# Padding the moving rows of a three-product fp16 matmul and reordering the products

### What is the reference?

```python
in_fts = jnp.einsum('ne,he->nh', inlayer2, W1)
logits = adj * ((in_fts @ w2 + b2)[:, None] + (in_fts @ w3 + b3)[None, :])
bias_mat = -1e9 * (1.0 - (adj > 0))
coefs = softmax(leaky_relu(logits, 0.01) + bias_mat, axis=1)
x = layernorm(x + coefs @ x)
# then three more layers: row-normalised diffusion with W, b and relu;
# a Chebyshev sum of 5 orders with theta; adj @ x
```

### Which lines change?

The tile `xh`, which holds the rows of y, gets room for 136 fp32 words in place of 129 for each row tile, so that an fp16 part of a row has 136 places (272 bytes), of which 129 are used. `w1_sb`, a tile of 128 x 256 that is read once at the start, moves into a part of `work`. In `weigh` the second and third product change places.

```diff
+    DX_ROOM = DX + 7
-        xh = sb("xh", [P, T * DX])
+        xh = sb("xh", [P, T * DX_ROOM])
         x3 = xh[:, :].rearrange("p (t d) -> p t d", t=T)
         y_parts = xh[:, :].bitcast(fp16).rearrange("p (t q d) -> p t q d", t=T, q=2)
...
-        w1_sb = sb("w1_sb", [P, 2 * P])
+        w1_sb = work[:, 4 * SPAN:4 * SPAN + 2 * P]
...
-                    y_top = y_parts[:, bass.ds(j, 1), 0, :].rearrange("p a d -> p (a d)")
-                    y_rest = y_parts[:, bass.ds(j, 1), 1, :].rearrange("p a d -> p (a d)")
+                    y_top = y_parts[:, bass.ds(j, 1), 0, 0:DX].rearrange("p a d -> p (a d)")
+                    y_rest = y_parts[:, bass.ds(j, 1), 1, 0:DX].rearrange("p a d -> p (a d)")
...
                     mm(att_acc(c, t), top, y_top, start=(first and t % PER_BANK == 0), stop=False,
                        skip_group_check=True)
-                    mm(att_acc(c, t), top, y_rest, start=False, stop=False, skip_group_check=True)
-                    last = mm(att_acc(c, t), rest, y_top, start=False, stop=False, skip_group_check=True)
+                    mm(att_acc(c, t), rest, y_top, start=False, stop=False, skip_group_check=True)
+                    last = mm(att_acc(c, t), top, y_rest, start=False, stop=False, skip_group_check=True)
```

More of the change, by code:

```diff
@@ L337, in _ @@
         def _(sp):
-            sp.dma_start(w1_sb[:, :], w1).then_inc(weights_in[0], 16)
+            sp.dma_start(w1_sb, w1).then_inc(weights_in[0], 16)
             for c in range(SPANS):
@@ L1277, in _ @@
                                 last = mm(att_acc(1, t), careful_weight[:, t * P:(t + 1) * P],
-                                          x3[:, bass.ds(j, 1), :].rearrange("p a d -> p (a d)"),
+                                          x3[:, bass.ds(j, 1), 0:DX].rearrange("p a d -> p (a d)"),
                                           start=(j0 == 0 and t % PER_BANK == 0), stop=False, skip_group_check=True)
```

### What does the profiler show before the change?

How to read it: one execution, slowest core, us unless ns; L and a number is a source line. 1 busy time by engine, 2 the same in 40 slices (tenths; PEclk the granted TensorE clock), 3 DMA queues, 4 the chain that set the end, 5 groups by cost and what they waited for, 6 DMA issues and landing times.

```text
span 966.7 us, 21831 instructions
## 1 busy us (share of the span) xinstructions
PE 936.3 (97%) x9818; PEld 849.4 (88%) x9818; DVE 432.5 (45%) x996; ACT 147.3 (15%) x409; POOL 59.2 (6%) x95
## 2 busy tenths in 40 slices
PE   7979999997999999999999999999999999999997
PEld 4869999996888888999999999999999999988886
DVE  2979999993456465111112212212123353343233
ACT  4623222242411111000000000000000010000000
POOL 2261432100000000000000000000000000000000
PEclk9979999997999999999999999999999999999999
DMA  9999999930000000000000000000000000000000
GB/s 307 146 116 106 99 106 116 110 57 3 2 1 2 1 1 1 1 1 1 1 1 1 1 2 1 1 1 1 1 1 1 2 1 1 1 12 13 22 23 23
DMA packets 24753, 31.21 MB, mean 32 GB/s; under 512 B 1504, under 2 KB 22496, under 8 KB 24160
## 3 DMA queue, kind: packets, MB, share of 16 engines
q0 software_dynamic: 18416, 20.45, 20.4%
q1 hardware_dynamic: 5968, 9.44, 2.7%
q10 hardware_dynamic: 288, 0.13, 0.1%
HBM read 78.25 MB, written 2.10 MB: 83 GB/s over the span
## 4 chain that ended last, share of the span: by engine, by line
PE 92%; DMA 3%; issue 2%; POOL 2%; DVE 1%; ACT 0%; DVEq 0%; POOLq 0%
PE bank L1381 58%; PE bank L1327 12%; PE bank L1215 6%; PE bank L1213 5%; PE bank L1216 5%; PE bank L1391 3%; DMA work<-x_nodes 3%; PE bank L1290 1%; PE bank L1304 1%; PE bank L1321 1%; POOL adj L414 1%; POOL th L449 0%; PE bank L1259 0%; PE bank L1199 0%; POOL work L421 0%
## 5 line engine op out<-in xcount | busy, mean ns | idle before, releaser
L1381 PE MATMUL bank<-work,adj 128*128 128x256 f16 x5120 | 580.5, 273 | 0.0
L1381 PEld LDWEIGHTS bank<-work,adj 128*128 128x128 fp8e4 x5120 | 501.2, 98 | 56.8 <-DVE work L1071 0.3
L1124 DVE SCALAR_TENSOR_TENSOR h<-bank,scales,h 128x256 f32<-128x256 f32 x64 | 31.0, 484 | 340.3 <-ACT h L665 340.3
L1213 PE MATMUL bank<-xh,work 128*128 (+1 forms) x1024 | 179.2, 220 | 3.8 <-DVE work L697 3.7
L1215 PE MATMUL bank<-xh,work 128*128 (+1 forms) x1024 | 179.1, 224 | 0.0
L1216 PE MATMUL bank<-xh,work 128*128 (+1 forms) x1024 | 179.0, 219 | 0.0
L697 DVE SCALAR_TENSOR_TENSOR work<-h,r_words,adj 128x1024 f32<-128x1024 f32 x128 | 163.9, 1292 | 17.1 <-PE bank L1216 12.4
L1327 PE MATMUL bank<-work,adj 128*128 128x257 f16 x1024 | 118.3, 274 | 0.6 <-DVE work L988 0.6
L1327 PEld LDWEIGHTS bank<-work,adj 128*128 128x128 fp8e4 x1024 | 100.2, 98 | 15.2 <-DVE work L988 0.9
L1213 PEld LDWEIGHTS bank<-xh,work 128*128 128x128 f16 x1024 | 99.7, 97 | 6.1 <-issue 5.9
L1216 PEld LDWEIGHTS bank<-xh,work 128*128 128x128 f16 x1024 | 102.4, 100 | 0.0
(11 more groups left out here) (159 smaller groups left out, 430.3 us busy)
## 6 DMA issues: line engine op xcount, KB each, us to landing
adj<-adj_blocks POOLq DMA_DIRECT2D x64, 256.0 KB, 18.0
adj<-in_t SPq DMA_DIRECT2D x4, 1024.0 KB, 8.7
adj<-x_nodes SPq DMA_DIRECT2D x4, 512.0 KB, 12.8
work<-x_nodes POOLq DMA_DIRECT2D x4, 512.0 KB, 7.6
out<-h SPq DMA_DIRECT2D x7, 256.0 KB, 2.2
tmp<-x_nodes POOLq DMA_DIRECT2D x3, 512.0 KB, 10.0
tmp<-x_nodes SPq DMA_DIRECT2D x1, 512.0 KB, 3.6
th<-theta SPq DMA_DIRECT2D x1, 320.0 KB, 19.8
```

Of the source, the lines that this page charges most:

```text
L1124: last = stt(new_b3[:, 2 * pair:2 * pair + 2, :], sums(n)[pair][:, :, 0, :], scale, low_sums(n, pair), ALU.mult, ALU.add)
L1213: mm(att_acc(c, t), top, y_top, start=(first and t % PER_BANK == 0), stop=False, skip_group_check=True)
L1381: last = mm(sums(n)[u // 2][:, u % 2, :, :].rearrange("p q d -> p (q d)"), adj3[:, j, t * P:(t + 1) * P], src[:, j, :, :].rearrange("p q d ...
```

### What were the times without the change?

| | before |
|---|---|
| median of 3 runs | 968.72 us (967.45 to 969.87) |
| the profiled execution's own time | 968.5 us |
| its span | 966.7 us |
| PE busy | 936.3 us (97%) |
| DVE busy | 432.5 us (45%) |
| mean granted TensorE clock | 0.988 |
| the attention's products (L1213, L1215, L1216) | 3 x 1024 |

### What happened to the run time?

New time over old: 0.9979, so close to no change.

The kernel with the change takes 966.35 us (median of 17 runs, 965.54 to 967.68) against 968.2 us for the kernel before (17 runs); the ratio is 0.9979 with a 95% interval of 0.9972 to 0.9986. About 2 us are gone, 0.2%. The profiled execution has a span of 964.4 us, 2.3 us less than before.

What follows compares the result with a forecast made beforehand. TensorE was taken to bound the later three attention blocks. With no product or weight load removed and the saving from shorter products put near zero, the forecast was 968.3 us, range 963.7 to 970.6 us.

Steps and rivals of the forecast that it cites:

- TensorE is the bound in the later three blocks: Attention: TensorE runs 768 products in 44.00 us without idle time, 57.3 ns each; one row tile takes 1.375 us, VectorE 1292 ns.
- No product and no weight load is taken out by the swap: Attention: padding and swapping leave the counts of products and weight loads unchanged, so only a shorter product moves the time.
- The extra time of a product over 53.8 ns: Attention products: 129 columns at 2.4 GHz are 53.8 ns, leaving 3.5 ns each, claimed not to depend on where rows start.
- the sum: The change's total effect on the kernel's time through shorter attention products, put near zero.
- VectorE's resume times: Attention: VectorE resumes every second tile, after 2.76 and 2.77 us; 1.7 ns saved in 16 products would show as 27 ns.
- The rival: Attention: aligned starts save 1.7 ns on 2304 products, 3.9 us, for 964.8 us; faster by over 0.3% had chance 0.27.
- The 1.7 ns: Saving per attention product from aligned row starts; 257-column products at 111.2 ns were compared with 256-column ones at 109.2 ns.

### Why the prediction missed a small gain

The main cause of the measured outcome: in the unpadded layout the lower part of each row of y began in the same 16 bytes in which the upper part, read by the product just before, had ended, and such a product had a pace of 60.7 ns where its neighbours had 56. With the padding all three have 56.5 to 56.8 ns: the long one lost 4 ns, the other two gained about 0.6 ns each, for a reason that is open. That is 2.8 ns less for three products, 0.72 us for a column block (45.17 to 44.45 us), 2.16 us for the three blocks in which TensorE is the bound. The kernel went from 968.2 to 966.35 us, ratio 0.9979 (0.9972 to 0.9986). The padding without the new order did the same (966.47 against 968.22 us).

Three runs tell this from the rivals (the order, the offset of a start, the change of offset from row to row). With the two parts of a row of y moved apart but every start at its old offset from 16 bytes, no one of the three stood out any more (56.6 to 57.1 ns). With the lower part stored ahead of the upper, still unpadded, the long pace (60.8 ns) went to the product whose upper part now followed its neighbour. And in the unpadded kernel with the new order, the first product of a row tile, whose row begins exactly where the row just read ended, took 59.5 to 59.6 ns where both lie in the same 16 bytes and 55.9 ns in every fourth tile, where a new 16 bytes begins.

The move of `w1_sb` was not run alone, but it is in every padded kernel, also in the one padded by one place only (2 bytes between the parts), where the long product stayed (60.3 ns), a block took 44.99 us and the kernel 967.49 against 968.22 us. The medians of all eight kernels, each known to about 1 us, go with the length of their blocks but for one pair that is 0.2 us apart: 966.35 and 966.47 us at 44.45 us a block, 966.68 at 44.60, 967.67 at 44.85, 967.49 at 44.99, and 968.2 to 968.7 us at 45.17 to 45.31.

How the gap and the 16-byte starts share it: with a gap between the parts but all starts at their old offsets (137 places) a block took 44.60 us, so the gap is worth 0.57 us of the 0.72 us there, and the starts at multiples of 16 bytes the other 0.15 us. With a gap and every start 2 bytes off a multiple of 16, a block took 44.85 us, every product 57.2 ns, so that in this layout the starts were worth 0.40 us.

The prediction, step by step:

- *TensorE is the bound in the later three blocks, so a shorter product moves the end.* This was right. The 2.16 us that the blocks lost are the size of the measured gain, and VectorE's wait for TensorE fell from 12.4 to 6.5 us. VectorE's own call stayed at 1293 ns.
- *No product and no weight load is taken out by the swap, so the time moves only if a product gets shorter.* Right: the new order alone took 968.6 us against 968.22 us, ratio 1.0001 (0.9992 to 1.001), and the long product moved with the lower part of y.
- *The extra time of a product over 53.8 ns "is thus not a matter of where the row starts", and the sum is near zero.* This is the step that failed. It rested on VectorE's resume times, which would have shown a difference between tiles whose upper part is at a multiple of 16 bytes and others. That there is no such difference in the unpadded kernel was read rightly: the upper parts had 56 ns in every tile. But the test said nothing of the lower part, which has the same neighbour in every tile and so the same extra in every tile. A cost that is there in every repetition can't be found by comparing repetitions; the durations of the three products, 219, 223 and 218 ns, showed it at once, and the prediction put the three into one average of 57.3 ns.
- *The rival, aligned starts that save 1.7 ns a product, 964.8 us.* The right sign, and twice the size: 0.9 ns a product (172.8 to 170.0 ns for three). The 1.7 ns came from a misread stretch: the 899 products between 300 and 400 us, taken as 257-column products of 111.2 ns, are those of the diffusion only in part. Groups of TensorE there and four pieces of the chain, kernel before:

```profile
L1327 PE MATMUL bank<-work,adj 128*128 128x257 f16 x573 | 66.0, 274 | 0.0
L1381 PE MATMUL bank<-work,adj 128*128 128x256 f16 x240 | 28.0, 273 | 0.0
...
308.13 10.78 PE bank L1327 x96
323.83 10.78 PE bank L1327 x96
...
387.33 3.49 PE bank L1381 x32
391.05 3.49 PE bank L1381 x32
```

  Alone, the diffusion's products take 112.3 ns (10.78 us for 96), 2.7 ns more than the 109.2 ns of 256 columns once 0.4 ns is taken off for the column more. By that the rival would have promised about 6 us, three times the gain: that its 3.9 us came as near as it did is in part luck. Most of the diffusion's products have the extra (below), in the attention only one of three had it. And the rival's mechanism, the offset of a start alone, bears only the smaller share (0.15 us of 0.72 us a block with the offsets of before).
- *Time and range.* 968.3 us was forecast, with 963.7 to 970.6 us and 0.65 for a change within 0.3%; 966.35 us lies in it, on the side of the rival. That the time was near the forecast doesn't make the reason right: the sum was put near zero, and a gain of 0.2% stands clear of noise.

Two statements of the Trainium skill bear on this. "TensorE: Matmul & The Clock Gate", in its section "Wait — 56ns, not 53.3ns?", has N / 2.4 GHz plus about 2.5 ns from the start of one warm product to the next; for 129 columns that is an estimate of 56.3 ns, and the trace has 56.7 ns after the change. The Trainium skill's "SBUF — State Buffer", section "Specifications (TRN2)", has cachelines of 16 bytes; the traces show the same unit, as the first product of a tile with the new order was short (55.9 ns) just where its row began at a multiple of 16 bytes. That a product takes 4 ns more because it begins in the 16 bytes in which the last one ended is shown by the runs here: 60.7 ns without a gap, 56.6 ns for the same product with one, at the same offsets. What inside the chip delays it is open.

Not settled: the first block ended 0.93 us earlier in the profile with the change, and over the eight profiles this mark lay between 86.8 and 88.9 us, without relation to the paces: it was 86.8 us with the parts 2 bytes apart and 88.1 us with room for 137 places. But the five profiles with `w1_sb` moved and the rows padded have it at 86.8 to 88.1 us and the three with neither at 88.2 to 88.9 us, so that an effect of the move on the first block isn't ruled out; with one profile of each it isn't shown either. Behind the attention about 0.7 us of the profile's lead is lost; in one place eight products took 1.36 us before (L1304) and 1.71 us after (L1305). The granted clock was 0.50 between 229 and 233 us in both profiles, and 0.52 before against 0.76 after in the next 4 us: the low stretch ended about 2 us earlier, while the attention ended 3 us earlier. No run isolates this.

### What carries over to other kernels?

Read the products of a loop body one by one before averaging them: one of three that is 4 ns longer is invisible in the mean and plain in the rows. Where rows that TensorE streams one after another lie packed and don't end at a multiple of 16 bytes, leave a gap so that none begins in the 16 bytes in which the one before ended; the starts themselves mattered less here. Before a price is taken from a stretch, look which products lie in it. And ask first which engine is the next bound: here VectorE's 1.3 us a tile stands just below TensorE's 1.36 us, so little more was to be had.

### What did the runs show of the hardware?

- A row that starts in the 16 bytes in which the row just read ended costs 4 to 5 ns (60.3 to 60.8 ns against 55.8 to 56.6 ns for the other two products of the same kernel), in all four kernels where the parts lie 0 or 2 bytes apart, and in none of the four with a gap of 14 or 16 bytes (56.5 to 57.2 ns; these are means over a place in the triple, and in one of the four, with room for 137 places, the first product of a row tile took up to 60.0 ns for a reason that is open).
- Ending and beginning without a gap costs nothing where the boundary is a multiple of 16 bytes: 55.9 ns against 59.5 to 59.6 ns, for the first product of a row tile in the unpadded kernel with the new order.
- The same is seen in a part of the kernel that no run changed. The diffusion (L1327) streams rows of 257 fp16 values packed at 514 bytes. From start to start, in the 25 unbroken passes over all 32 rows, the product with the row j takes 109.2 to 109.6 ns where j is a multiple of 8 and 112.4 to 114.0 ns for all others. Every eighth row begins at a multiple of 16 bytes, behind a row that ended there; all others begin in their predecessor's last 16 bytes. Eight rows are 4112 bytes, no multiple of 32, and rows 8 and 16 are equally short, so the unit is 16. The orders' products (L1381, 256 columns, rows of 512 bytes) take 109.2 ns for one column less. Padding those rows wasn't tried.
- An offset of 2 bytes for every row cost 0.5 ns a product of 129 columns (57.2 against 56.7 ns).
